# Expert biases of a routed mixture: from TensorE bias products to a GpSimd sum that VectorE adds

## The edit

The three experts' bias rows are spread over all partitions once at the start, by three row-selecting float32 products, into `bias_all`. For each batch GpSimd then makes `mix_bias`, the sum of the three rows weighted by the route, in five operations of 128x256: for batches 0 and 1 behind the route, for 2 and 3 behind the adds of 0 and 1. VectorE's first mix operation takes `mix_bias` as its addend. Of the bias products only the gate's stays on TensorE.

```diff
--- before.py
+++ after.py
@@ -39,8 +39,11 @@
 
 SETUP = (
     [("cond", 0)] + [("turn_w", i) for i in range(3)] + [("turn_e2", i) for i in range(EC // 2)]
-    + [("query", 0), ("e_b2", 0)] + [("ada", i) for i in range(5)]
+    + [("query", 0), ("e_b2", 0)] + [("ada", i) for i in range(5)] + [("bias", i) for i in range(2)]
 )
+
+N_BIAS_ROWS = 12
+BIAS_STEPS = 2 * E - 1
 
 FOLDS = (
     [("anchor", i) for i in range(4)] + [("anchor_router", 0)]
@@ -207,7 +210,8 @@
 
 
         bias_parts = sb("bias_parts", [P, C], BF16)
-        row_of = sb("row_of", [P, E + 1, P], BF16)
+        row_of = sb("row_of", [P, P], BF16)
+        bias_all = sb("bias_all", [P, E, C])
         router_b = sb("router_b", [E, NG, G])
         vectors = sb("vectors", [P, NG, NV, G])
         minus_half = sb("minus_half", [P, G])
@@ -302,6 +306,8 @@
         w_sum = sb("w_sum", [P, G])
         logitT = th[0:E, 0, :]
         logit = sb("logit", [P, G, E])
+        mix_bias = sb("mix_bias", [P, 2, C])
+        bias_term = sb("bias_term", [P, C])
         l_max = w_max
         l_exp = logit
         l_sum = w_sum
@@ -336,7 +342,7 @@
         names = ("filled4 filled5 filled6 filled7 drained4 drained5 drained6 drained7 "
                  "var_ready rstd_ready xn_ready var_ready_b rstd_ready_b xn_ready_b "
                  "scored maxed exped picked turned copied inverted widened valued inv_copied o_ready dve_step act_step "
-                 "th_ready hidden_ready wmax_ready wgt_ready lexp_ready "
+                 "th_ready hidden_ready wmax_ready wgt_ready lexp_ready routed bias_step "
                  "gate_ready summed x_loaded loaded moved").split()
         R = {n: sem(n) for n in names}
         filled = {i: R[f"filled{i}"] for i in (4, 5, 6, 7)}
@@ -488,12 +494,27 @@
                                    base=-32 * i, pattern=[[-1, E + 1], [0, P]], channel_multiplier=1)\
                     .then_inc(s_const, 1)
                 pool.wait_ge(s_const, 6 + i)
-            pool.tensor_copy(row_of[:, :, :], row_of32[:, :, :]).then_inc(s_const, 1)
+            pool.tensor_copy(row_of[:, :], row_of32[:, E, :]).then_inc(s_const, 1)
 
             def rstd_a(k):
 
                 pool.wait_ge(R["var_ready"], k)
                 pool.tensor_tensor(rstd[:, :], var_eps[:, :], minus_half[:, :], ALU.pow).then_inc(R["rstd_ready"], 1)
+
+            def mixed_bias(b):
+
+                n = BIAS_STEPS * (G * (now[0] - 1) + b)
+                o = mix_bias[:, b % 2, :]
+                if n:
+                    pool.wait_ge(R["bias_step"], n)
+                pool.tensor_scalar(o, bias_all[:, 0, :], route[:, b, 0:1], None, ALU.mult).then_inc(R["bias_step"], 1)
+                for e in range(1, E):
+                    pool.tensor_scalar(bias_term[:, :], bias_all[:, e, :], route[:, b, e:e + 1], None, ALU.mult)\
+                        .then_inc(R["bias_step"], 1)
+                    pool.wait_ge(R["bias_step"], n + 2 * e)
+                    pool.tensor_tensor(o, o, bias_term[:, :], ALU.add).then_inc(R["bias_step"], 1)
+                    if e < E - 1:
+                        pool.wait_ge(R["bias_step"], n + 2 * e + 1)
 
             def round_(r):
                 now[0] = r
@@ -518,6 +539,12 @@
                         pool.wait_ge(drained[b], n + 1)
                         pool.tensor_tensor(mix[:, k, :], mix[:, k, :], x2[:, k, :], ALU.add)\
                             .then_inc(R["summed"], 1)
+                        if k < 2:
+                            mixed_bias(k + 2)
+                    elif name == "route":
+                        pool.wait_ge(R["routed"], r)
+                        mixed_bias(0)
+                        mixed_bias(1)
 
             rstd_a(1)
             pool.drain().then_inc(s_ready, 1)
@@ -566,6 +593,13 @@
                         for i in range(3):
                             last = mm(ps[32 * i:32 * i + E, 0:C], eb2T[:, c, :], out_w[:, c, :], start=c == 0,
                                       stop=c == KC - 1)
+                elif name == "bias":
+                    if k == 0:
+                        pe.wait_ge(s_const, 9)
+                        pe.wait_ge(s_dve, N_BIAS_ROWS)
+                    for e in range(2 * k, min(2 * k + 2, E)):
+                        last = mm(ps[:, e % 2 * C:(e % 2 + 1) * C], row_of32[0:E, e, :], bias_rows[0:E, :], start=True,
+                                  stop=True)
                 elif name == "e2_out":
                     drained_of("turn_e2", k)
                     for r in range(2):
@@ -889,8 +923,10 @@
                         o = ps[:, side * C:(side + 1) * C]
                         for j in chunks:
                             w = w_e2[:, j, :] if e < E else w_g2[:, j - EC, :]
-                            mm(o, hidden[:, j, k * P:(k + 1) * P], w, start=j == chunks[0], stop=False)
-                        last = mm(o, row_of[:, e, :], bias_parts[:, :], start=False, stop=True)
+                            last = mm(o, hidden[:, j, k * P:(k + 1) * P], w, start=j == chunks[0],
+                                      stop=e < E and j == chunks[-1])
+                        if e == E:
+                            last = mm(o, row_of[:, :], bias_parts[:, :], start=False, stop=True)
                     last.then_inc(f, 1)
 
             def round_(r):
@@ -942,6 +978,9 @@
                 elif name == "e_b2":
                     for i in range(3):
                         last = f_(bias_rows[32 * i:32 * i + E, :], ps[32 * i:32 * i + E, 0:C], ACT.Copy)
+                elif name == "bias":
+                    n = min(2, E - 2 * k)
+                    last = f_(bias_all[:, 2 * k:2 * k + n, :].rearrange("p e c -> p (e c)"), ps[:, 0:n * C], ACT.Copy)
                 elif name == "e2_out":
                     last = f_(w_e2[:, 2 * k:2 * k + 2, :].rearrange("p c n -> p (c n)"), ps[:, :], ACT.Copy,
                               scale=0.5)
@@ -1346,9 +1385,9 @@
                     dve.wait_ge(R["lexp_ready"], now[0])
                     after(step(v.tensor_reduce(l_sum[:, :], l_exp[:, :, :], AX.X, ALU.add)))
                     after(step(v.reciprocal(l_sum[:, :], l_sum[:, :])))
-                    route_step[0] = step(v.scalar_tensor_tensor(
+                    v.scalar_tensor_tensor(
                         route[:, :, :], l_exp[:, :, :], 0.5, l_sum[:, :].unsqueeze(2).to_broadcast([P, G, E]),
-                        ALU.mult, ALU.mult))
+                        ALU.mult, ALU.mult).then_inc(R["routed"], 1)
                 elif name == "expert_v":
                     ps, d = take(use_b("expert", k))
                     if k >= 2:
@@ -1363,8 +1402,10 @@
                     silu_done(EC + 1)
                 elif name == "mix0":
                     ps, d = take(use_b("mix", 2 * k))
-                    after(route_step[0])
-                    after(step(v.tensor_scalar(mix[:, k, :], ps[:, 0:C], route[:, k, 0:1], None, ALU.mult)))
+                    dve.wait_ge(R["routed"], now[0])
+                    dve.wait_ge(R["bias_step"], BIAS_STEPS * (G * (now[0] - 1) + k + 1))
+                    after(step(v.scalar_tensor_tensor(mix[:, k, :], ps[:, 0:C], route[:, k, 0:1], mix_bias[:, k % 2, :],
+                                                      ALU.mult, ALU.add)))
                     v.scalar_tensor_tensor(mix[:, k, :], ps[:, C:2 * C], route[:, k, 1:2], mix[:, k, :],
                                            ALU.mult, ALU.add).then_inc(d, 1)
                 elif name == "mix1":
@@ -1378,7 +1419,6 @@
                     v.scalar_tensor_tensor(mix[:, k, :], gate_th[:, k % 2, :], 1.0, mix[:, k, :],
                                            ALU.add, ALU.mult).then_inc(d, 1)
 
-            route_step = [0]
             def round_(r):
                 now[0] = r
                 if r == 0:
@@ -1419,6 +1459,7 @@
             for i in range(3):
                 r = slice(32 * i, 32 * i + E)
                 done(v.tensor_tensor(bias_rows[r, :], bias_rows[r, :], out_b3[r, :], ALU.add))
+            assert setup[0] == N_BIAS_ROWS
             settle()
             rest = bias_rows
             for i in range(3):
```

## The computation

```python
router_probs = softmax(combined @ router_W + router_b)            # E = 3 experts
h = silu(einsum('btc,ecr->bter', combined, e_w1) + e_b1)
expert_out = einsum('bter,erh->bteh', h, e_w2) + e_b2             # one bias of 256 per expert
routed = sum(expert_out * router_probs[..., None], axis=-2)
g = sigmoid(silu(combined @ gate_w1 + gate_b1) @ gate_w2 + gate_b2)
return x + g * (routed @ out_w + out_b)
```

## Baseline

| | before |
|---|---|
| median of 3 runs | 3816.81 us (3816.34 to 3830.34) |
| profiled execution, its own time | 3828.86 us |
| its span in the profile | 3827.1 us |
| granted TensorE clock, mean | 0.974 |
| TensorE matmuls, busy | 3479.6 us (91%) |
| VectorE, busy | 2536.0 us (66%) |
| ScalarE, busy | 1710.4 us (45%) |
| GpSimd, busy | 166.7 us (4%), 270 instructions |

### Profiler output for the unedited kernel

One profiled execution on the slowest core, in us unless ns is written; L12 is line 12 of the kernel. 1 busy time (PEld: TensorE's weight loads), 2 busy tenths in 40 slices (PEclk: granted clock), 3 DMA queues, 4 the chain that ended last, 5 costly groups with the idle time before them and its releaser, 6 DMA issues.

```text
span 3827.1 us, 54042 instructions
## 1 busy us (share of the span) xinstructions
PE 3479.6 (91%) x17304; PEld 2011.6 (53%) x17304; DVE 2536.0 (66%) x11710; ACT 1710.4 (45%) x5056; POOL 166.7 (4%) x270
## 2 busy tenths in 40 slices
PE   6779999998999999999999999999899999999978
PEld 5445554545555454555545555454555545555545
DVE  1575948668494775849577594866849487584942
ACT  3445363543535344363534536354353534436321
POOL 0000000000000000000000000000000000000000
PEclk7889999999999999999999999999999999999989
DMA  5000000000000000000000000000000000000000
GB/s 184 23 1 23 7 3 20 7 23 7 23 4 4 23 6 23 7 6 19 5 23 7 23 7 1 23 6 23 7 23 4 4 23 6 23 7 1 15 3 6
DMA packets 51383, 61.87 MB, mean 16 GB/s; under 512 B 13305, under 2 KB 43676, under 8 KB 50588
## 3 DMA queue, kind: packets, MB, share of 16 engines
q1 hardware_dynamic: 51100, 58.42, 4.5%
HBM read 33.25 MB, written 8.39 MB: 11 GB/s over the span
## 4 chain that ended last, share of the span: by engine, by line
PE 39%; DVE 33%; issue 19%; ACT 6%; POOL 1%; SPq 1%; DVEq 0%; POOLq 0%; ACTq 0%
PE bank L804 9%; PE bank L701 6%; PE bank L814 6%; DVE left L1202 5%; DVE left L1212 5%; DVE prob L1222 4%; DVE top L1199 4%; DVE top L1209 4%; PE score L652 3%; PE score L664 3%; DVE z L1356 2%; PE bank L686 2%; DVE hidden L1300 2%; ACT prob L1001 2%; PE bank L723 2%
## 5 line engine op out<-in xcount | busy, mean ns | idle before, releaser
L1001 ACT ACTIVATE prob<-score,neg_max 128x128 f32<-128x128 f32 x2048 | 654.2, 376 | 657.4 <-DVE neg_max L1205 585.4
L804 PE MATMUL bank<-hB,w_m 128*128 128x512 f32 x1024 | 474.4, 602 | 15.5 <-ACT hB L985 9.7
L892 PE MATMUL bank<-w_e,hidden 128*128 128x256 f32 x1536 | 365.7, 383 | 47.6 <-DVE xnb L1378 27.9
L877 PE MATMUL bank<-hB,w_e 128*128 128x512 f32 x768 | 379.0, 617 | 30.7 <-DVE z L1356 30.0
L877 PE MATMUL bank<-xnb,w_e 128*128 128x512 f32 x768 | 364.7, 597 | 0.0
L1100 ACT ACTIVATE th<-z 128x512 f32<-128x512 f32 x224 | 141.2, 630 | 475.2 <-DVE z L1356 475.2
L652 PE MATMUL score<-kM,qT 32*128 32x256 f32 x2048 | 302.3, 407 | 34.8 <-ACT probT L1016 29.6
L664 PE MATMUL score<-ident,prob 128*128 128x128 f32 x2048 | 273.6, 278 | 61.9 <-DVE prob L1222 59.7
L892 PEld LDWEIGHTS bank<-w_e,hidden 128*128 128x128 f32 x1536 | 276.7, 190 | 100.7 <-DVE xnb L1378 35.3
L664 PEld LDWEIGHTS score<-ident,prob 128*128 128x128 f32 x2048 | 240.9, 143 | 165.7 <-issue 84.6
L1016 ACT ACTIVATE probT<-score 128x1024 f32<-128x1024 f32 x256 | 263.0, 1027 | 108.8 <-PE score L664 108.8
(11 more groups left out here) (191 smaller groups left out, 5005.5 us busy)
## 6 DMA issues: line engine op xcount, KB each, us to landing
x_in<-in_x SPq DMA_DIRECT2D x16, 512.0 KB, 3.8
ctx_a<-in_ctx SPq DMA_DIRECT2D x16, 512.0 KB, 3.9
ctx_b<-ctx_a SPq DMA_DIRECT2D x16, 512.0 KB, 2.9
ctxT_b<-ctxT_a SPq DMA_DIRECT2D x16, 512.0 KB, 3.7
out<-xnb SPq DMA_DIRECT2D x64, 128.0 KB, 1.7
w_ada<-in_L_xcond_w_ada SPq DMA_DIRECT2D x1, 2304.0 KB, 8.8
w_m<-in_L_xcond_w_m SPq DMA_DIRECT2D x1, 2048.0 KB, 13.8
e<-in_L_xcond_e_w SPq DMA_DIRECT2D x3, 512.0 KB, 6.9
```

Source lines behind the costliest of these rows:

```text
L804: last = mm(ps[:, :], w_m1[:, kk, c0:c0 + P], hB[:, kk, :], start=kk == 0, stop=kk == KC - 1)
L877: last = mm(bank[b][:, :], w[:, k0 + kk, c0:c0 + P], source[:, kk, :], start=k0 + kk == 0, stop=k0 + kk == 2 * KC - 1)
L892: mm(o, hidden[:, j, k * P:(k + 1) * P], w, start=j == chunks[0], stop=False)
L1001: last = f_(prob[:, k % 2, j, :], score[:, k % 2, j, :], ACT.Exp, scale=float(D) ** -0.5, bias=neg_max[:, k % 2, j:j + 1], **kw)
```

## Measured

The kernel now needs 0.63% more time.

| | before | after |
|---|---|---|
| median of 6 runs | 3823.81 us (3816.34 to 3830.34) | 3847.91 us (3841.83 to 3855.86) |
| profiled execution, its own time | 3828.86 us | 3847.80 us |
| VectorE, busy | 2536.0 us | 2562.9 us |
| GpSimd, busy | 166.7 us, 270 instructions | 440.7 us, 590 instructions |
| TensorE matmuls, busy | 3479.6 us | 3470.5 us |

The ratio is 1.0063, with a 95% interval of 1.0050 to 1.0076: slower by 24 us.

The account below looks back on a forecast made before the run. VectorE was taken to set the pace in the mix steps at a group's end. Last group's gain, waits and start-up summed to about -2.4 + 3 + 1 us, near nothing: 3818 us, range 3808 to 3832.

Parts of the forecast that it names:

- The step that failed: Beside attention, GpSimd's additions and copies that run now slow nothing visible; the forecast sum has no term for GpSimd slowing VectorE.
- The rival that was named: GpSimd's new 14 us per group slow VectorE by 20%: 2.8 us per group, 45 us, 3862 us; slower by over 0.5%: 0.11.
- VectorE sets the mix beside attention: Four mix steps at a group's end: top-k passes and mix operations follow each other on VectorE without a TensorE step.
- the twelve products per group: Bias products removed from TensorE, 2.4 us per group, 38 us over 16; in fifteen groups beside attention this becomes idle time.
- The row read for TensorE's wait: Before one group of products, TensorE was said to wait for VectorE's last mix operation, 1.32 us before them.
- the last group alone gains: Only the last group, with nothing beside it, should give most of its 2.4 us.
- the start-up: Kernel start: three more products and two more evictions, guessed at 1 us.
- the widening copy, later behind the sums: Next widening on GpSimd moves from 1811 to about 1815 us; its user comes at 1820, so it costs nothing.
- GpSimd's sum: Five new GpSimd operations per batch, 0.40 us for one input, 0.73 for two: 2.7 us, say 3.5 with waits.
- A removed product: One bias product on TensorE: 0.11 us from its start to the next product's, estimated 0.2 us with its weight load.
- VectorE's extra waits: One more semaphore wait per mix on VectorE, put at 0.05 us each, 3 us in all.

## Afterwards

### Why the prediction was wrong

The forecast was 3818 us, near no change, with 0.11 for slower by over 0.5%; it came out 0.63% slower.

**The main cause.** GpSimd's new sums read SBUF while VectorE selects the top k of the cross-attention, and in each of 15 groups hold up five of VectorE's operations: three `prob`, the masking of the probabilities with two inputs in SBUF (0.73, 0.47 and 0.81 us instead of 0.29), and two `neg_max`, a small scaling from SBUF to SBUF (0.56 and 0.28 us instead of 0.17). A fourth `prob` (0.37 us) meets GpSimd's widening copy, which now stands behind the sums. That is 1.7 us together, in a stretch that VectorE sets. The group went from 226.6 to 228.4 us, 27 us over fifteen; the medians differ by 24, since the last group got 1.3 us shorter and the time lost at half the TensorE clock varies from execution to execution. With the sums alone put beside the kernel before, their result unread, it took 1.0059 of its time; with memsets about as long in their place, 1.0000.

**The step that failed** was that GpSimd's work beside VectorE costs nothing because the adds and copies that already ran there slowed nothing visible. They had slowed nothing because of what they happened to run beside. In the kernel before, the copy at 1811.22 us ran beside a `MAX8`, which has one input:

```profile
1811.08 0.82 DVE L1199 MAX8 top<-score 128x8 f32<-128x128 f32 x4
...
1811.22 0.40 POOL L510 COPY p_inv_wide<-p_inv 128x256 f32<-128x256 f32 x1 [0.33 <-DVE p_inv L1232]
```

Not one `prob` or `neg_max` overlapped with GpSimd there. In the changed kernel ten operations stand in a row behind the route and five behind each of two adds, and some of them fall on operations of VectorE that have to wait for them. Here is one, GpSimd's addition and the `prob` that starts 0.14 us after it, which ends 0.15 us after the addition does:

```profile
1743.67 0.72 POOL L515 TENSOR_TENSOR mix_bias<-mix_bias,bias_term 128x256 f32<-128x256 f32 x1
...
1743.81 0.73 DVE L1261 SCALAR_TENSOR_TENSOR prob<-left,prob 128x128 f32<-128x128 f32 x1
...
1744.48 0.28 DVE L1261 SCALAR_TENSOR_TENSOR prob<-left,prob 128x128 f32<-128x128 f32 x1
```

And here is the copy that had slowed nothing, now beside a `prob`:

```profile
1824.48 0.40 POOL L531 COPY p_inv_wide<-p_inv 128x256 f32<-128x256 f32 x1
...
1824.65 0.37 DVE L1261 SCALAR_TENSOR_TENSOR prob<-left,prob 128x128 f32<-128x128 f32 x1
```

The rival that was named, GpSimd slowing VectorE, was the right one; its price of 45 us came from a general slowing by 20%, 2.8 us per group, where the traces show a few operations that wait, 1.8 us per group, and the rest as long as ever.

**Right:** that VectorE sets the mix beside attention and that the twelve products per group leave as idle time of TensorE. With the sum left out and the products gone an undisturbed group took the same 226.6 us as before. (The row read for TensorE's wait names the second of a batch's four mix operations, which empties the bank, and not the last.) Also right: that the last group alone gains, and that the start-up costs next to nothing. Half right: that the widening copy, later behind the sums, costs nothing. Nobody waits longer for its result, as the 1.0000 with memsets shows, but the copy itself now holds a `prob` up by 0.08 us in each group.

**Mis-sized:** GpSimd's sum was put at 3.5 us per batch, with 0.40 us for the scaling by the copy's row. It took 0.92 us (the scaling, with a scalar per partition, isn't priced by the copy), and two batches took 9.3 us. The length alone costs nothing, as memsets about as long show; that shorter sums would have met fewer of VectorE's operations was not tested. A removed product was put at 0.2 us with its weight load, 2.4 us per group; the last group's gain of 1.3 us over twelve products is 0.11 us each, the distance from its start to the next product's, with nothing added for the load. VectorE's extra waits were put at 3 us and cost nothing that shows: with the waits and the new operation, but neither sums nor fewer products, the ratio was 1.0007 (0.9998 to 1.0016).

**Not expected:** fewer products on TensorE may cost rather than save. With the products gone and no sums the kernel took 1.0023 (1.0011 to 1.0035), with more time at half the TensorE clock in its trace (118.7 us from 300 us on, 79.0 before); with the products put back it took 1.0007 (0.9998 to 1.0016). Whether the clock is all of it stays open.

### What to carry to other kernels

Work moved to an engine that is 4% busy isn't free: before it goes to GpSimd, list what VectorE runs at that moment, and mark its operations with two SBUF inputs and its small SBUF-to-SBUF scalings. A row in which GpSimd's work "slowed nothing" proves it only for the operations that it overlapped with. When GpSimd's work grows, list also what it pushes back: the copy behind the sums was moved onto an operation that it now holds up. And an engine that waits for another in the stretch at hand gave nothing back here when its own work was cut; it only waited longer.

### What the runs showed of the hardware

- The wait is the length of what is left of GpSimd's reading, not a general slowing. A `neg_max` that starts 0.20 us into a 0.73 us addition takes 0.56 us and ends as the addition does, 0.03 us behind it; a `prob` ends 0.15 us behind the addition. `MAX8` and `MATCH_REPLACE8` (the selection's other operations) are no longer beside the same sums than elsewhere: 293 and 283 ns at most, against 301 and 285. Why `neg_max`, which has one input as they have, waits and they don't, no run here settles.
- GpSimd's scaling lets go before it ends. Into a scaling of 0.92 us, a `neg_max` that starts 0.21 us after it takes 0.28 us, one that starts 0.38 us after it the usual 0.17, and a `prob` that starts 0.58 us after it 0.29. The copy, with one tensor as input too, does not: a `prob` that starts 0.17 us into it ends 0.14 us behind it, much as beside an addition. The Trainium skill, page "SBUF — State Buffer", section "Who interferes with whom", has a VectorE instruction in a two-port mode and a GpSimd instruction contend for one pair of ports, which whoever issues first keeps for the whole instruction. For the additions this case agrees (0.56 us), for the scalings the measured 0.17 us says otherwise, if `neg_max` runs in such a mode, which no run here shows.

```profile
1828.20 0.92 POOL L512 TENSOR_SCALAR bias_term<-bias_all,route 128x256 f32<-128x256 f32 x1
...
1828.41 0.28 DVE L1244 TENSOR_SCALAR neg_max<-top 128x4 f32<-128x4 f32 x1
```

- It goes the other way too: the scaling that starts amid four `prob` takes 1.19 us instead of 0.93.
- With memsets about as long in the place of the sums, `neg_max` ended up to 0.77 us after its start, 0.02 us behind the memset's end, and VectorE started its next operation 0.08 us behind that start all the same, in all 60 cases beside a memset: a longer duration in the profile, 25.5 us in all, and no time lost. Some of the `MAX8` behind it end late in the same way, by up to 0.69 us after their start.
- A short stretch at half the TensorE clock costs by its place. In the changed kernel thirteen of the same length lie 101 to 107 us behind a route; the ten that begin by 102.5 us cost nothing that shows, the three at about 106 us 1.0 us each.
